# Attention scores from stacks of 64 rows, two in the array at a time, and values weighed in two halves

## What was changed

The stacks of a head get 64 rows: heads 0 and 1 of a group lie in rows 0 to 63, heads 2 and 3 in rows 64 to 127, four rows to a channel, three for the products and a fourth that is zero but for two, which hold the maximum. All four groups have a slot of their own, so that no rows wait for a slot. Neighbouring score matmuls take heads of different halves. The fourth row is cleared by a small DMA after its group is done, before the next sequence's scores use it. The qkv weights are laid into the new order of channels when they are split, in 8 strided operations of GpSimd and 8 of VectorE. `weigh_values` is called twice for each step, for queries 0 to 255 and 256 to 511: the first call comes after the third score block of the next step, the second at that step's end.

```diff
-MAXROW = 96
-STK = MAXROW + 2
-SLOTS = 3
+HALF = P // 2
+MAXROW = 3
...
-        k_stack = sb("k_stack", [P, SLOTS, GH * T], F32R)
-        q_stack = sb("q_stack", [P, SLOTS, GH * T], F32R)
+        k_stack = sb("k_stack", [P, NG, 2 * T], F32R)
+        q_stack = sb("q_stack", [P, NG, 2 * T], F32R)
...
+        def max_column(n):
+            return n % 2 * (MG // 2) + n % MG // 2
+        def max_head(n):
+            return max_column(n) // NT
+        def step_head(s, i):
+            return (i + 1 + LEAD + 5 * min(s, 3)) % 2 * 2 + i // 2
+        def rows_of(head):
+            return slice(HALF * (head // 2), HALF * (head // 2 + 1))
+        def stack_at(head):
+            return T * (head % 2)
...
-                    sp.dma_start(f32(k_stack[HD * slot:HD * (slot + 1), g % SLOTS, :]),
+                    sp.dma_start(f32(k_stack[slot::4, g, :]),
...
+            def clear_max(wait, g):
+                wait("scoresT", MG * (g + 1))
+                sp.dma_start(f32(q_stack[MAXROW::32, g, :]), f32(q_stack[MAXROW + 4::32, g, :]))\
+                    .then_inc(stack_in[g], 16)
...
-                at = T * hd
-                pe.matmul(bank[max_bank(n, first)], q_stack[0:80, g % SLOTS, at + P * i:at + P * (i + 1)],
-                          k_stack[0:80, g % SLOTS, at:at + T], start=True, stop=True).then_inc(S["scores"], 1)
+                at, half = stack_at(hd), rows_of(hd)
+                pe.matmul(bank[max_bank(n, first)], q_stack[half, g, at + P * i:at + P * (i + 1)],
+                          k_stack[half, g, at:at + T], start=True, stop=True).then_inc(S["scores"], 1)
...
-                    pe.matmul(bank[scoresT_bank(n)], k_stack[0:STK, g % SLOTS, T * i + P * kb:T * i + P * (kb + 1)],
-                              q_stack[0:STK, g % SLOTS, T * i:T * (i + 1)], start=True, stop=True)\
+                    at, half = stack_at(step_head(s, i)), rows_of(step_head(s, i))
+                    pe.matmul(bank[scoresT_bank(n)], k_stack[half, g, at + P * kb:at + P * (kb + 1)],
+                              q_stack[half, g, at:at + T], start=True, stop=True)\
                         .then_inc(S["scoresT"], 1)
...
-                def weigh_values(s):
+                def weigh_values(s, half):
...
+                    g, kb, cols = s // NT, s % NT, HALVES[half]
+                    if not half:
+                        wait("exped", GH * (s + 1))
+                        if kb == 0 and g >= 1:
+                            wait("attT_made", g)
                     for i in range(GH):
-                        last = pe.matmul(bank[6][VW * i:VW * (i + 1), :], v_ext[:, kb, GH * g + i, :],
-                                         probs_ring[:, s % PROBS, i, :], start=(kb == 0), stop=(kb == NT - 1))
-                    last.then_inc(S["pv_done"], 1)
+                        last = pe.matmul(bank[6][VW * i:VW * (i + 1), cols], v_ext[:, kb, GH * g + i, :],
+                                         probs_ring[:, s % PROBS, i, cols], start=(kb == 0 and not half),
+                                         stop=(kb == NT - 1 and half == 1))
+                    if half:
+                        last.then_inc(S["pv_done"], 1)
...
                         if s >= LAST and i == 2:
-                            weigh_values(s - 1)
+                            weigh_values(s - 1, 0)
+                            weigh_values(s - 1, 1)
+                        if 0 < s < LAST and i == 2:
+                            weigh_values(s - 1, 0)
                         between(s, i)
...
                     if 0 < s < LAST:
-                        weigh_values(s - 1)
-                weigh_values(STEPS - 1)
+                        weigh_values(s - 1, 1)
+                for half in range(2):
+                    weigh_values(STEPS - 1, half)
```

More of the change, by code:

```diff
@@ L187, in max_bank, with stack_count @@
             return 5 if n < LEAD else (4, 5, 3)[(n - LEAD) % 3]
+        def max_column(n):
[8 more added lines that the diff above has]
+            return T * (head % 2)
+        def stack_count(b, ahead=0):
+            return b * 112 + (ahead * 112 + 96)
         def scoresT_bank(n):
@@ L199, in tower_kernel @@
         consts = sem("consts")
-        split_h, split_l = sem("split_h"), sem("split_l")
+        split_h, split_l, qk_split = sem("split_h"), sem("split_l"), sem("qk_split")
         g_made, g_split_h = sem("g_made"), sem("g_split_h")
@@ L227, in seq_waits, with as_loaded, as_used, value_weights @@
             return wait
+        def as_loaded(k, half):
+            return wstage[:, 1024 + 3 * D * k:1024 + 3 * D * k + 2 * D]\
+                .rearrange("p (g d h r) -> p g d h r", g=2 * NG, h=2, r=2)[:, :, :, half, :]
+        def as_used(c, k, half):
+            return wqkvT[c][:, k, 0:2 * D]\
+                .rearrange("p (g h d r) -> p g h d r", g=2 * NG, h=2, r=2)[:, :, half, :, :]
+        def value_weights(t):
+            return t.rearrange("p (k n) -> p k n", k=ND)[:, :, 2 * D:3 * D]
+        QK_SPLIT = 2
         SPLITS = [(toep, 0, T, 0), (wvT, T, ND * D, 0), (wqkvT, 1024, ND * 3 * D, 1), (woT, 2560, ND * D, 1)]
@@ L247, in _ @@
                          A["woT"].rearrange("(k p) n -> p k n", p=P)).then_inc(w_loaded[1], 16)
-            sp.dma_start(qk_bias[:, :], A["qk_bias"]).then_inc(small_loaded, 16)
+            for g in range(2):
+                for half in range(2):
+                    at = GR * g + 2 * HD * half
+                    sp.dma_start(qk_bias[at:at + 2 * HD, :],
+                                 bass.AP(A["qk_bias"].tensor, 4 * (GR * g + 2 * half), [[16, HD], [4, 2], [1, 4]]))\
+                        .then_inc(small_loaded, 16)
             sp.dma_start(v_bias[:, :], A["v_bias"].partition_broadcast(P)).then_inc(small_loaded, 16)
@@ L281, in q_rows @@
                         wait("qk_l", g + 2)
-                    sp.dma_start(f32(q_stack[HD * slot:HD * (slot + 1), g % SLOTS, :]),
+                    sp.dma_start(f32(q_stack[slot::4, g, :]),
                                  f32(qk[part][GR * (g % 2):GR * (g % 2 + 1), 1, :])).then_inc(stack_in[g], 16)
@@ L289, in stack_max, with stacks @@
                 for part in range(2):
-                    sp.dma_start(f32(q_stack[MAXROW + part:MAXROW + part + 1, g % SLOTS, :]),
+                    sp.dma_start(f32(q_stack[MAXROW + 32 * part::HALF, g, :]),
                                  f32(neg_max[part][:, g % 2, :])).then_inc(max_in[g], 16)
-            def first_stacks(wait):
+            def clear_max(wait, g):
+                wait("scoresT", MG * (g + 1))
+                sp.dma_start(f32(q_stack[MAXROW::32, g, :]), f32(q_stack[MAXROW + 4::32, g, :]))\
+                    .then_inc(stack_in[g], 16)
+            def stacks(wait):
                 for g in range(2):
@@ L298, in first_stacks @@
                 stack_max(wait, 0)
-                k_rows(wait, 2)
-                q_rows(wait, 2)
-            first_stacks(seq_waits(sp, 0))
+                for g in range(2, NG):
+                    k_rows(wait, g)
+                    q_rows(wait, g)
+            stacks(seq_waits(sp, 0))
             def sequence(b, more):
                 wait = seq_waits(sp, b)
[L308 to L313, removed]
+                for g in range(1, NG):
+                    stack_max(wait, g)
+                    if more:
+                        clear_max(wait, g - 1)
                 if more:
+                    clear_max(wait, NG - 1)
                     wait("pv_done", STEPS)
                     sp.dma_start(idx_row, A["idx"][b + 2].partition_broadcast(P)).then_inc(idx_in, 16)
-                    first_stacks(seq_waits(sp, b, 1))
+                    stacks(seq_waits(sp, b, 1))
                 for i in range(0, NT, 1 if more else 2):
@@ L357, in _ @@
                 pool.wait_ge(w_loaded[load], 32)
+                if n == QK_SPLIT:
+                    for k in range(ND):
+                        for half in range(2):
+                            pool.tensor_scalar(as_used(0, k, half), as_loaded(k, half), 1.0, 0.0, ALU.mult, ALU.add)\
+                                .then_inc(qk_split, 1)
+                    pool.tensor_scalar(value_weights(flat(dst[0])), value_weights(wstage[:, at:at + width]), 1.0, 0.0,
+                                       ALU.mult, ALU.add).then_inc(split_h, 1)
+                    continue
                 pool.tensor_scalar(flat(dst[0]), wstage[:, at:at + width], 1.0, 0.0, ALU.mult, ALU.add)\
                     .then_inc(split_h, 1)
-            pool.wait_ge(small_loaded, 16 * 6)
+            pool.wait_ge(small_loaded, 16 * 9)
             def inverse_std(wait, norm, part, first, last):
@@ L414, in _ @@
             act.wait_ge(consts, 4)
-            act.activation(q_stack[0:MAXROW, :, :].rearrange("p s n -> p (s n)"),
-                           iota_free[0:MAXROW, 0:1].broadcast_to([MAXROW, SLOTS * GH * T]), ACT.Copy)\
+            act.activation(q_stack[:, :, :].rearrange("p s n -> p (s n)"),
```

(50 more changed lines are left out.)

## The computation

```
h = tok(x)                                   # a token-mixing layer on one-hot tokens
xn = layernorm(h)
q, k, v = split(xn @ qkv_w.T + qkv_b)        # 16 heads of 16 channels
attn = softmax(q @ k.T / sqrt(16))           # 512 x 512 for each head
h = h + (attn @ v) @ out_w.T + out_b
h = h + ffn(layernorm(h))                    # hidden width 1024, gelu, with small extra terms of rank 16
```

## Where the time went without the edit

| | |
|---|---|
| time, median of 3 runs | 493.62 us (490.69 to 494.01) |
| the profiled execution | 492.92 us, span 491.2 us |
| TensorE (PE) busy | 469.4 us, 96% |
| VectorE (DVE) busy | 335.5 us, 68% |
| ScalarE (ACT) busy | 275.2 us, 56% |
| chain that ended last | PE 86%, DVE 6%, ACT 3%, issue 3%, DMA 1% |
| of it L1166 / L1155 / L1077 | 13% / 13% / 11% |
| window 183.08 to 205.98 us (22.90 us) | PE 22.78, DVE 18.88, ACT 15.55 us busy, granted clock 1.00 |

### One profiled run, no edit

How to read it: one execution, slowest core, us unless ns; L and a number is a source line. 1 busy time by engine, 2 the same in 40 slices (tenths; PEclk the granted TensorE clock), 3 DMA queues, 4 the chain that set the end, 5 groups by cost and what they waited for, 6 DMA issues and landing times.

```text
span 491.2 us, 8285 instructions
## 1 busy us (share of the span) xinstructions
PE 469.4 (96%) x2665; PEld 329.3 (67%) x2665; DVE 335.5 (68%) x727; ACT 275.2 (56%) x502; POOL 62.8 (13%) x88
## 2 busy tenths in 40 slices
PE   4989899999999999999999999999999999998995
PEld 2967644675878854575878855575878855535784
DVE  3674998745877888745877887745877888715624
ACT  6556266775354476675354377675354377684441
POOL 3118100000300320000300320000300320001200
PEclk9889999999999999999999999999999999999999
DMA  8509024000440234000440234000350144000001
GB/s 220 198 4 126 24 43 67 3 2 23 81 50 0 46 64 65 1 1 21 76 52 0 40 69 65 1 1 21 72 56 0 35 75 66 3 1 1 0 1 43
DMA packets 14836, 21.12 MB, mean 43 GB/s; under 512 B 3168, under 2 KB 7136, under 8 KB 14816
## 3 DMA queue, kind: packets, MB, share of 16 engines
q1 hardware_dynamic: 14528, 20.61, 23.7%
q10 hardware_dynamic: 288, 0.26, 0.2%
HBM read 5.92 MB, written 2.10 MB: 16 GB/s over the span
## 4 chain that ended last, share of the span: by engine, by line
PE 86%; DVE 6%; ACT 3%; issue 3%; DMA 1%; DVEq 0%; SPq 0%; POOL 0%
PE bank L1166 13%; PE bank L1155 13%; PE bank L1077 11%; PE bank L1350 10%; PE bank L1339 10%; PE bank L953 8%; PE bank L1058 5%; DVE row_max L704 4%; PE bank L977 3%; PE bank L1254 2%; PE bank L993 2%; PE bank L971 2%; PE bank L1182 1%; PE bank L1041 1%; PE bank L1345 1%
## 5 line engine op out<-in xcount | busy, mean ns | idle before, releaser
L704 DVE TENSOR_REDUCE row_max<-bank 128x1 f32<-128x512 f32 x256 | 163.0, 684 | 46.9 <-PE bank L1077 45.7
L509 ACT ACTIVATE probs<-bank 128x512 f32<-128x512 f32 x256 | 138.1, 604 | 69.2 <-PE bank L1155 68.6
L1077 PE MATMUL bank<-k_stack,q_stack 80*128 80x512 f32 x256 | 105.0, 416 | 2.0 <-DVE row_max L704 1.0
L1155 PE MATMUL bank<-q_stack,k_stack 98*128 98x512 f32 x256 | 99.4, 426 | 0.5 <-ACT probs L509 0.2
L1155 PEld LDWEIGHTS bank<-q_stack,k_stack 98*128 98x128 f32 x256 | 45.4, 189 | 57.9 <-ACT probs L509 38.9
L1166 PE MATMUL bank<-probs,v_ext 128*32 128x512 f32 x512 | 68.2, 605 | 0.7 <-ACT probs L509 0.7
L1077 PEld LDWEIGHTS bank<-k_stack,q_stack 80*128 80x128 f32 x256 | 48.0, 188 | 23.8 <-DVE row_max L704 16.2
L1350 PE MATMUL bank<-w_h,hot 128*128 128x272 f32 x256 | 57.1, 289 | 0.0
L1350 PEld LDWEIGHTS bank<-w_h,hot 128*128 128x128 f32 x256 | 43.6, 189 | 1.2 <-ACT hot L547 0.9
L365 POOL TENSOR_TENSOR rstd<-var_eps,minus_half 128x2 f32<-128x2 f32 x16 | 11.7, 731 | 249.1 <-DVE var_eps L655 249.1
L1350 PE MATMUL bank<-w_l,hot 128*128 128x272 f32 x128 | 37.0, 289 | 0.0
(11 more groups left out here) (178 smaller groups left out, 768.5 us busy)
## 6 DMA issues: line engine op xcount, KB each, us to landing
k_stack<-qk_h SPq DMA_DIRECT2D x32, 128.0 KB, 3.9
q_stack<-qk_h SPq DMA_DIRECT2D x32, 128.0 KB, 5.0
k_stack<-qk_l SPq DMA_DIRECT2D x16, 128.0 KB, 4.4
q_stack<-qk_l SPq DMA_DIRECT2D x16, 128.0 KB, 5.3
out_dram<-h SPq DMA_DIRECT2D x14, 128.0 KB, 3.8
probs<-in_idx_dram SPq DMA_DIRECT2D x5, 256.0 KB, 3.2
probs<-in_wqkvT_dram SPq DMA_DIRECT2D x1, 768.0 KB, 7.4
probs<-in_w2T_dram SPq DMA_DIRECT2D x1, 768.0 KB, 7.9
```

The lines of the kernel that those rows point to most:

```text
L509: act.activation(probs_ring[:, s % PROBS, i, :], bank[scoresT_bank(n)], ACT.Exp, scale=float(HD) ** -0.5).then_inc(S["exped"], 1)
L704: dve.reduce_max(row_max[:, g % 2, at:at + 1], bank[max_bank(n, first)], axis=AX.X)\
L1077: pe.matmul(bank[max_bank(n, first)], q_stack[0:80, g % SLOTS, at + P * i:at + P * (i + 1)], k_stack[0:80, g % SLOTS, at:at + T], start=Tr ...
L1155: pe.matmul(bank[scoresT_bank(n)], k_stack[0:STK, g % SLOTS, T * i + P * kb:T * i + P * (kb + 1)], q_stack[0:STK, g % SLOTS, T * i:T * (i ...
```

## A guess before measuring

TensorE was taken to bound attention while maxima are taken, with VectorE's 2.55 us a step the bound after the change. 493.6 - 17 (pairing) + 8 (lone visits) = 484.6 us; predicted 485 us, range 468 to 498.

## Timing with the edit

Slower: a run takes 7.8% more time than it did.

The changed kernel takes 531.55 us, median of 5 runs (529.91 to 534.64), against 493.62 us: 1.0776 times the time before, 95% interval 1.073 to 1.0823. It is slower by 38 us, outside the forecast range. Beside the experiments the kernel before was timed anew: median 493.95 us beside the first four, 492.79 us beside the last.

A forecast was written before the change was run, and what follows sets the result against it.

The forecast's parts named there:

- The price of a visit: Feed-forward: 63 lone score matmuls each switch row tiling and back, at an estimated 0.13 us, giving back 8 us.
- Its rival way to a slower end: Each tiling switch drains 0.3 us, lone scores cost 19 us, pairing gains only 9 us: 504 us; slower given 0.18.
- The pairing in plain steps: Attention with maxima: a pair costs what one matmul does, eight scores fall from 2.0 to 1.0 us, step about 2.65 us.
- 0.4 us for every one of the 43 steps with maxima: Attention with maxima: 10.75 steps in each of 4 sequences each get 0.4 us shorter, a gain of 17 us.
- In the steps after the maxima the pairs gain what the second weighing and the switches cost: Attention after the maxima: gain from pairs and cost of second weighing and switches about cancel; no net term in the sum.
- New DMAs and strided splitting off the path or small: New DMAs and strided splitting of the weights: off the path or small, no term in the sum.

The follow-up runs named there:

- the first four: Lone scores on 128 rows in the changed kernel, 497.46 us; on 64 in the kernel before, 524.86; values whole in changed, 521.53; halved in before, 1.0367 times.
- the last: Changed kernel with lone score matmuls on 128 rows and values weighed in one piece: 493.85 us, ratio 1.0041.

## Review

### Why the prediction was wrong

**Main cause.** Score matmuls that contract over 64 rows and stand alone between matmuls of 128 rows cost 0.35 us more a visit, where TensorE has no slack. There are 84 of them: 21 in the prologue, and 21 in and just behind each of three feed-forward stages. The stretches that hold them make 30.7 of the 41.7 us between the two profiles. With these alone put on 128 rows again, the changed kernel took 497.46 us instead of 531.55. With these alone put on 64 rows, the kernel before took 524.86 us instead of 493.95. In that kernel a feed-forward stage went from 34.87 to 42.13 us. The start-to-start spacing from such a matmul to the next is 0.43 us instead of 0.23, and the spacings ahead of it and behind the next one are 0.22 us instead of 0.13. A matmul of 64 rows is not slow by itself: inside attention two of different halves start within 0.01 to 0.11 us of each other. The Trainium skill, TensorEngine Tiling (Array Packing), section Tiling Modes (Key Properties), says that changing the tiling mode, and not just the tile, drains the engine. The trace agrees in the longer spacings at each change; the draining itself it does not show.

**The price of a visit: the step that failed.** The prediction named these lone matmuls and the switch, but put 0.13 us on a visit, an estimate for which it gave no row, and so 8 us. Measured: 0.35 us, and 22 us in the three feed-forward stages. It also left out the 21 in the prologue, which ends 7.4 us later; 6.3 us of that went when they were put on 128 rows (62.02 against 68.33 us). Its rival way to a slower end had the mechanism right, at 0.3 us a visit, and still came to only 504 us: it too left the prologue out and let pairing gain 9 us.

**The pairing in plain steps: right.** The prediction had two score matmuls of different halves run in the time of one, and a step at 2.65 us instead of 3.06. Plain steps of the changed kernel took 2.55, 2.87 and 2.46 us at the full clock (a fourth 3.34 us, with a wait of 0.59 us for the DMA of the maxima), and with the values weighed in one piece 2.76 us.

**0.4 us for every one of the 43 steps with maxima, 17 us in all: wrong.** That is 4.3 us a sequence, and supposes that each step is a plain one. At the full clock the stage with maxima went from 33.45 to 31.68 us, 1.8 us and not 4.3. A step that holds the transposes of the weighed values went from 3.50 to 3.91 us: the first weighing half of a group now came ahead of ScalarE's copy and waited 0.6 us there, 6.0 us in all. With the values in one piece, where this wait is gone, such a step still took 3.40 us, 0.3 us of it a wait for ScalarE's exponentials. Its transposes also contract over 128 rows and so add changes of tiling; no run prices these alone.

**In the steps after the maxima the pairs gain what the second weighing and the switches cost: wrong.** That part went from 22.68 to 25.37 us, and over four sequences it cost 8.8 us. With the values weighed in one piece it took 23.13 us, so 2.2 of the 2.7 us a sequence were the halves. Undoing the halves alone gave 10 us back (521.53 us); adding them alone to the kernel before cost about 18 us (510.97 and 514.45 us in the two quicker of four runs, against 493.95), so they are a cost of their own.

**New DMAs and strided splitting off the path or small: right.** TensorE waited 1.1 us in all for the DMA of the maxima, and with the pairing alone the prologue ended at 60.13 us against 60.93.

**The clock: not foreseen.** In the profile of the changed kernel, three of the four attention stages with maxima had a mean granted clock of 0.85 or 0.86 and took 34.85 to 35.62 us; the one at full clock took 31.68. So over these four stages the change lost 2.2 us instead of gaining 7. With the lone matmuls on 128 rows and the values in one piece, pairing alone took 493.85 us against 492.79. There the shorter steps were given back in three places: a mean clock of 0.90 to 0.95 in the same stages, 7.4 us of waits for ScalarE's exponentials (0.2 before), and 0.5 us that the part after the maxima took longer (23.13 against 22.68). How much of it is the clock stays open; nor is it shown what made the clock fall.

### What to carry to other kernels

Row tiling, here the use of the array as two halves of 64 rows, gained time in this kernel only where score matmuls ran in pairs. Before halving the contraction rows, count each place where such a matmul has neighbours of 128 rows, in every stage and in the prologue, and price each lone visit from a row of the trace (0.35 us here; a pair saves at best one spacing of 0.23 us, an estimate from the kernel before). Where a matmul has no partner, keep it in the tiling of its neighbours: 84 lone visits cost about 30 us here, and one contraction range took them out, at the price that those maxima are then of two heads' sum. Cutting an operation that sits in another column tiling in two adds visits as well: about 18 us here.

### What the hardware showed that was not expected

- The cost of a switch falls on both neighbours. Where matmuls of 128 and of 64 rows alternate one by one, as in the prologue, every start is 0.43 us behind the last instead of 0.23. Timeline of the changed kernel:

```profile
50.22 0.50 PE L1158 MATMUL bank<-toep_h 128*128 128x512 f32 x1
50.65 0.50 PE L1145 MATMUL bank<-k_stack,q_stack 64*128 64x512 f32 x1
51.08 0.50 PE L1061 MATMUL bank<-wvT_h,hot 128*128 128x256 f32 x2
```

- The shortened attention stage often ran at the lower clock. Windows of 1.5 us in the third sequence of the changed kernel:

```profile
311.76:313.26 1.50, 1.16 (x9) 0.68 (x8) 0.93 (x2) 1.50 (x4) 0.00 (x0) 1.00 0.92 197
313.26:314.76 1.50, 1.48 (x6) 0.66 (x5) 1.50 (x4) 1.50 (x4) 0.00 (x0) 1.00 0.91 217
314.76:316.26 1.50, 1.50 (x13) 0.64 (x11) 1.50 (x4) 1.47 (x3) 0.00 (x0) 1.00 0.74 253
316.26:317.76 1.50, 1.50 (x11) 0.50 (x3) 1.22 (x3) 0.31 (x1) 1.07 (x2) 0.50 0.00 0
...
326.76:328.26 1.50, 1.50 (x16) 0.64 (x14) 0.94 (x2) 0.80 (x2) 0.00 (x0) 1.00 0.03 8
```

  About 4.5 us after attention starts, the granted clock falls to 0.50, 1.2 GHz, for some 10 us, and the stage takes 34.85 us instead of 31.68. Ahead of the fall TensorE had nine and then six matmuls in 1.5 us, nearly all for scores, while VectorE took one maximum after the other; the only wait that the profile names there is 0.34 us for ScalarE. The first values are weighed 0.4 us before the fall. In the second sequence the same counts came first (nine, six, thirteen) and the clock stayed at 1.00, so what tips it is open. That it comes oftener with the change is more than one execution's chance: the mean granted clock of the whole kernel was 0.966 to 0.973 in all five runs of the changed kernel, 0.983 to 0.989 in the four with the lone matmuls on 128 rows, 0.953 to 0.973 in the ten with the pairing alone, and 0.976 to 0.998 in the twenty of the kernel before that were timed beside the experiments. It does not need pairs: with nothing changed but the lone matmuls on 64 rows, the first attention stage of the kernel before had a mean clock of 0.87 and took 36.67 us instead of 34.63.
